# A quantised 3x3 convolution on normalised images: packed vectors, image 0 on two queues, another order of the front

**Profiler page.** How to read it: one execution, slowest core, us unless ns; L and a number is a source line. 1 busy time by engine, 2 the same in 40 slices (tenths; PEclk the granted TensorE clock), 3 DMA queues, 4 the chain that set the end, 5 groups by cost and what they waited for, 6 DMA issues and landing times.

```text
span 113.2 us, 2106 instructions; the slowest of 8 cores (110.9 to 113.2 us)
## 1 busy us (share of the span) xinstructions
PE 89.6 (79%) x650; PEld 63.5 (56%) x650; DVE 92.6 (82%) x122; ACT 70.9 (63%) x106; POOL 57.5 (51%) x50
## 2 busy tenths in 40 slices
PE   0000682933999999999999999999799999999970
PEld 0000662512674886668488658848684775757650
DVE  2317699799944599879999997999998899999792
ACT  0006704388356997899849789995957982934030
POOL 6509084899099101099697019999301400870700
PEclk9999998595579999999999999999999999999999
DMA  2869999992000200430042033004303300033074
GB/s 37 206 185 324 316 319 337 313 337 106 6 0 0 104 0 0 177 116 0 0 182 101 0 131 152 6 3 182 110 0 155 121 8 0 6 155 128 0 298 168
DMA packets 4618, 13.56 MB, mean 120 GB/s; under 512 B 1024, under 2 KB 1792, under 8 KB 4224
## 3 DMA queue, kind: packets, MB, share of 16 engines
q1 hardware_dynamic: 4032, 13.44, 34.1%
q10 hardware_dynamic: 576, 0.00, 0.3%
HBM read 7.01 MB, written 6.42 MB: 119 GB/s over the span
## 4 chain that ended last, share of the span: by engine, by line
PE 50%; DVE 13%; POOL 11%; issue 10%; DMA 9%; ACT 3%; SPq 1%; ACTq 0%; DVEq 0%; POOLq 0%
PE rows L868 26%; PE rows L912 12%; PE mid L899 12%; DMA xt<-in_x 9%; POOL pairs L388 4%; POOL pairs L385 3%; POOL rest L306 2%; DVE rest L748 2%; DVE wclip L727 2%; DVE shift L619 2%; ACT xn L482 2%; POOL scale L393 1%; DVE xn L625 1%; DVE stats L695 1%; DVE xt L796 1%
## 5 line engine op out<-in xcount | busy, mean ns | idle before, releaser
L868 PE MATMUL rows<-head,wT 128*128 128x280 f16 (+2 forms) x144 | 37.2, 295 | 4.8 <-DVE rest L748 3.8
L868 PE MATMUL rows<-rest,wT 128*128 128x280 f16 (+2 forms) x144 | 37.1, 295 | 0.0
L912 PE MATMUL rows<-phead,wF 128*128 128x280 f16 (+1 forms) x96 | 21.6, 272 | 0.0
L912 PE MATMUL rows<-prest,wF 128*128 128x280 f16 (+1 forms) x96 | 21.6, 272 | 0.0
L385 POOL TENSOR_TENSOR pairs<-xt 128x1008 f32<-128x1008 f32 x8 | 19.2, 2406 | 3.5 <-DMA xt<-in_x 3.5
L868 PEld LDWEIGHTS rows<-head,wT 128*128 128x128 f16 x144 | 14.6, 102 | 10.1 <-issue 5.8
L645 DVE SCALAR_TENSOR_TENSOR prest<-pairs,scale,phead 128x2016 f16<-128x2016 f32 x8 | 19.1, 2387 | 0.2 <-DVE ybias L759 0.2
L899 PE MATMUL mid<-phead,wF 128*128 128x504 f16 x48 | 18.1, 377 | 0.2 <-issue 0.2
L899 PE MATMUL mid<-prest,wF 128*128 128x504 f16 x48 | 18.1, 377 | 0.0
L500 ACT ACTIVATE phead<-pairs,scale 128x2016 f16<-128x2016 f32 x8 | 15.7, 1969 | 2.8 <-DVE pairs L638 2.8
L868 PEld LDWEIGHTS rows<-rest,wT 128*128 128x128 f16 x144 | 14.5, 101 | 4.2
(11 more groups left out here) (98 smaller groups left out, 135.0 us busy)
## 6 DMA issues: line engine op xcount, KB each, us to landing
xt<-in_x SPq DMA_DIRECT2D x3, 1568.0 KB, 16.4
out<-xt SPq DMA_DIRECT2D x7, 504.0 KB, 2.9
out<-xt SPq DMA_DIRECT2D x7, 280.0 KB, 2.3
xt<-in_x SPq DMA_DIRECT2D x3, 392.0 KB, 8.7
wraw<-in_L_conv_w SPq DMA_DIRECT2D x2, 288.0 KB, 4.3
out<-xt SPq DMA_DIRECT2D x2, 252.0 KB, 2.5
xt<-in_x SPq DMA_DIRECT2D x2, 196.0 KB, 9.4
out<-xt SPq DMA_DIRECT2D x1, 196.0 KB, 2.2
```

The costliest lines, as they stand in the source:

```text
L868: ins = pe.matmul(rows[u % 2][:, b, 0:r1 * W - r0 * W], wT[:, tap, :], part[:, e % 2, r0 + dy:r1 + dy, dx:dx + W], start=(tap == 0 and par ...
L912: ins = pe.matmul(to, wF[:, dx, m, :], part[:, 2 * p0 + odd:2 * p1 + odd - 1:2, dx:dx + W], start=(dx == 0 and n == 0), stop=(dx == 2 and ...
```

**Old kernel.**

- time, median of 3 (range): 113.67 us (113.5 to 124.71)
- profiled execution, span of the slowest core: 113.2 us
- spans of the 8 cores: 110.9 to 113.2 us
- busy share: PE, DVE, ACT, POOL: 79%, 82%, 63%, 51%
- PE busy in 36 to 60 us: 23.74 of 24 us
- image 0 and weights begin to load, first differences by GpSimd: 1.06 us, 14.62 us
- shift of image 0, first matmul of the first edge, first matmul of the first set: 20.91 us, 27.36 us, 34.20 us
- granted TensorE clock, mean of 20 to 24, 24 to 27.4, 27.4 to 36, 36 to 60 us: 0.71, 0.76, 0.70, 1.00
- chain that ended last, share of PE, DVE, POOL, DMA: 50%, 13%, 11%, 9%

**Task.**

```python
def _gn(v, G=32, eps=1e-05):            # x: (32, 128, 56, 56) float32
    g = v.reshape(B_, G, C_ // G, H_, W_)
    m = jnp.mean(g, axis=(2, 3, 4), keepdims=True)
    s = jnp.var(g, axis=(2, 3, 4), keepdims=True)
    return ((g - m) / jnp.sqrt(s + eps)).reshape(v.shape)

def conv(x, w, gamma, beta, mean, var):  # w: (128, 128, 3, 3)
    fact = gamma * jax.lax.rsqrt(var + EPS)
    ws = w * fact[:, None, None, None]
    delta = jnp.max(jnp.abs(ws), axis=(1, 2, 3), keepdims=True) / 127
    wq = clip(round(ws / delta), -128, 127) * delta
    y = conv_general_dilated(x, wq, (1, 1), [(1, 1), (1, 1)])
    bias = beta - mean * fact
    y = y + (round(bias / delta) * delta)[None, :, None, None]
    return jnp.where(y >= 0, y, 0.125 * y)

out = x + conv(_gn(x), w, gamma, beta, mean, var)
```

**Change tried.** The four vectors are stacked by the host into one array of 128 by 4 and come in one load on ScalarE's queue. The weights come in one load instead of two, image 0 in three (5, 2 and 1 of its 8 chunks) instead of five, the first of them on ScalarE's queue and the others on SyncE's. A small ScalarE activation stands ahead of the wait for the vectors. On VectorE the whole chain of the weights and the constants of the epilogue stand before the statistics, the clips after the fifth chunk, and the pair sums of the first set after the first rest. GpSimd starts the first differences when the first load of image 0 is in, and waits for the first rest before the differences of the second and third set. Six operations on one element each change their form.

```diff
-    LOADS = (2, 2, 2, 1, 1)
+    LOADS = (5, 2, 1)
...
+        def load_first(eng, n):
+            lo = sum(LOADS[:n]) * CROWS * W
+            hi = lo + LOADS[n] * CROWS * W
+            eng.dma_start(xt[:, 0, lo:hi], x_d[0, :, lo:hi]).then_inc(x0_in[n], 16)
...
         @block.sync
         def _(sp):
-            wv = w.rearrange("o i h w -> o (i h w)")
-            for n in range(2):
-                sp.dma_start(wraw[:, n * WHALF:(n + 1) * WHALF], wv[:, n * WHALF:(n + 1) * WHALF]).then_inc(w_in[n], 16)
-            for n, chunks in enumerate(LOADS):
-                lo = sum(LOADS[:n]) * CROWS * W
-                hi = lo + chunks * CROWS * W
-                sp.dma_start(xt[:, 0, lo:hi], x_d[0, :, lo:hi]).then_inc(x0_in[n], 16)
+            sp.dma_start(wraw[:, :], w.rearrange("o i h w -> o (i h w)")).then_inc(w_in, 16)
+            load_first(sp, 1)
+            load_first(sp, 2)
             for i in range(1, B):
                 sp.dma_start(xt[:, i, :], x_d[i, :, :]).then_inc(x_in[i - 1], 16)
             for u, (i, _) in enumerate(UNITS[:U - 2]):
...
             gp.affine_select(out=average[:, :, :], in_=average[:, :, :], compare_op=ALU.is_ge, fill=0.0, base=GSIZE - 1,
                              pattern=[[GSIZE, GROUPS], [0, GSIZE]], channel_multiplier=-1).then_inc(average_ok, 1)
 
+            gp.wait_ge(const_ok, 1)
             gp.wait_ge(prep, 1)
-            gp.wait_ge(const_ok, 1)
             gp.tensor_tensor(rsq[:, :], vareps[:, :], power[:, :], ALU.pow).then_inc(rsq_ok, 1)
 
             gp.wait_ge(combine_ok, 3)
...
                 i, _ = UNITS[u]
                 k = set_no(u)
                 lo, hi = rows_of(u)
-                image_loaded(gp, i)
+                if u == 1:
+                    gp.wait_ge(x0_in[0], 16)
+                else:
+                    image_loaded(gp, i)
                 if k >= RING:
 
                     gp.wait_ge(prest_ok, k - RING + 1)
...
 
             differences(1)
             group_scale(0)
+            gp.wait_ge(rest_ok, 1)
             differences(3)
             differences(5)
             for u in range(U):
...
 
         @block.scalar
         def _(act):
-            for n, (v, landed) in enumerate(((var, scale_in), (gamma, scale_in), (mean, shift_in), (beta, shift_in))):
-                act.dma_start(par[:, n:n + 1], v.rearrange("(c a) -> c a", a=1)).then_inc(landed, 16)
+            act.dma_start(par[:, :], affines).then_inc(par_in, 16)
+            load_first(act, 0)
+            act.wait_ge(eps_ok, 1)
+            act.activation(parts_of[:, 0, 0, 0:1], eps[:, :], ACT.Copy)
 
             def sums(i, part):
 
...
 
 
             act.wait_ge(prep, 2)
+            act.wait_ge(w_in, 16)
             for n in range(2):
-                act.wait_ge(w_in[n], 16)
                 act.activation(ws[:, n * WHALF:(n + 1) * WHALF], wraw[:, n * WHALF:(n + 1) * WHALF], ACT.Copy,
                                scale=fact[:, :]).then_inc(ws_ok, 1)
 
...
                 dve.tensor_scalar(centre[:, 0, :], gmean, -1.0, None, ALU.mult).then_inc(centre_ok, 1)
                 dve.tensor_scalar(centre2[:, 0, :], gmean, -2.0, None, ALU.mult).then_inc(centre_ok, 1)
                 dve.wait_ge(dev_ok, 1)
-                dve.scalar_tensor_tensor(spread[:, :], dev[:, :], dev[:, :], chan[:, 1:2], ALU.mult,
-                                         ALU.add).then_inc(spread_ok, 1)
+                dve.tensor_scalar(spread[:, :], dev[:, :], dev[:, :], chan[:, 1:2], ALU.mult,
+                                  ALU.add).then_inc(spread_ok, 1)
 
             def first_image_variance():
 
...
             def first_image_shift():
                 dve.wait_ge(scale_ok, 1)
                 dve.wait_ge(centre_ok, 2)
-                dve.tensor_tensor(shift[:, 0, :], centre[:, 0, :], scale[:, 0, :], ALU.mult).then_inc(shift_ok, 1)
+                dve.tensor_scalar(shift[:, 0, :], centre[:, 0, :], scale[:, 0, :], None, ALU.mult).then_inc(shift_ok, 1)
 
             def normalise(u):
 
...
                 dve.wait_ge(x0_in[next(m for m in range(len(LOADS)) if n < sum(LOADS[:m + 1]))], 16)
                 dve.bn_stats(stats[:, n, :], xt[:, 0, n * CROWS * W:(n + 1) * CROWS * W]).then_inc(bn_ok, 1)
 
-            dve.wait_ge(w_in[0], 16)
+            dve.wait_ge(par_in, 16)
+            dve.tensor_scalar(vareps[:, :], par[:, 0:1], BN_EPS, None, ALU.add).then_inc(prep, 1)
+            dve.wait_ge(rsq_ok, 1)
+            dve.tensor_scalar(fact[:, :], par[:, 1:2], rsq[:, :], None, ALU.mult).then_inc(prep, 1)
+            dve.wait_ge(w_in, 16)
             dve.tensor_reduce(amax[:, 0:1], wraw[:, 0:WHALF], AX.X, ALU.max, apply_absolute_value=True).then_inc(amax_ok, 1)
-            dve.wait_ge(scale_in, 32)
-            dve.tensor_scalar(vareps[:, :], par[:, 0:1], BN_EPS, None, ALU.add).then_inc(prep, 1)
-            dve.wait_ge(w_in[1], 16)
             dve.tensor_reduce(amax[:, 1:2], wraw[:, WHALF:], AX.X, ALU.max, apply_absolute_value=True).then_inc(amax_ok, 1)
-            dve.wait_ge(rsq_ok, 1)
-            dve.tensor_tensor(fact[:, :], par[:, 1:2], rsq[:, :], ALU.mult).then_inc(prep, 1)
-
+            dve.wait_ge(prep, 2)
             dve.wait_ge(amax_ok, 2)
-            dve.wait_ge(prep, 2)
             dve.tensor_scalar(amaxs[:, :], amax[:, :], fact[:, :], None, ALU.mult).then_inc(prep, 1)
-            chunk_stats(0)
             dve.wait_ge(prep, 3)
             dve.tensor_reduce(wmax[:, :], amaxs[:, :], AX.X, ALU.max, apply_absolute_value=True).then_inc(prep, 1)
-            chunk_stats(1)
             dve.wait_ge(prep, 4)
             dve.tensor_scalar(delta[:, :], wmax[:, :], 1.0 / QMAX, None, ALU.mult).then_inc(prep, 1)
-            chunk_stats(2)
             dve.wait_ge(prep, 5)
             dve.reciprocal(rdelta[:, :], delta[:, :]).then_inc(prep, 1)
-            for n in range(3, CHUNKS):
-                chunk_stats(n)
-            dve.wait_ge(bn_ok, CHUNKS)
-            dve.bn_aggr(chan[:, :], stats[:, :, :].rearrange("p b s -> p (b s)")).then_inc(chan_ok, 1)
+            dve.tensor_scalar(mfact[:, :], par[:, 2:3], fact[:, :], None, ALU.mult).then_inc(prep, 1)
+            dve.wait_ge(prep, 7)
+            step(8, dve.tensor_scalar(bias[:, :], par[:, 3:4], mfact[:, :], None, ALU.subtract))
+            step(9, dve.tensor_scalar(bstep[:, :], bias[:, :], rdelta[:, :], ROUND, ALU.mult, ALU.add))
+            step(10, dve.tensor_scalar(bint[:, :], bstep[:, :], ROUND, None, ALU.subtract))
+            dve.tensor_scalar(yscale[:, :], delta[:, :], BEND / LIFT, None, ALU.mult).then_inc(epi_ok, 1)
+            dve.tensor_scalar(fscale[:, :], delta[:, :], BEND / LIFT / 2.0, None, ALU.mult).then_inc(epi_ok, 1)
+            dve.tensor_scalar(nfscale[:, :], delta[:, :], -BEND / LIFT / 2.0, None, ALU.mult).then_inc(epi_ok, 1)
+            dve.tensor_scalar(ybias[:, :], bint[:, :], BEND, delta[:, :], ALU.mult, ALU.mult).then_inc(epi_ok, 1)
 
             def clip(n):
 
...
                 dve.tensor_scalar(wclip[:, half], wround[:, half], ROUND + QMAX, ROUND - QMAX - 1.0, ALU.min,
                                   ALU.max).then_inc(wclip_ok, 1)
 
+            for n in range(LOADS[0]):
+                chunk_stats(n)
             clip(0)
-
             clip(1)
+            for n in range(LOADS[0], CHUNKS):
+                chunk_stats(n)
+            dve.wait_ge(bn_ok, CHUNKS)
+            dve.bn_aggr(chan[:, :], stats[:, :, :].rearrange("p b s -> p (b s)")).then_inc(chan_ok, 1)
             first_image_spread()
-            dve.wait_ge(shift_in, 32)
-            dve.tensor_tensor(mfact[:, :], par[:, 2:3], fact[:, :], ALU.mult).then_inc(prep, 1)
-            pair_sums(1)
             first_image_variance()
-            dve.wait_ge(prep, 7)
-            step(8, dve.tensor_tensor(bias[:, :], par[:, 3:4], mfact[:, :], ALU.subtract))
-            dve.tensor_scalar(bstep[:, :], bias[:, :], rdelta[:, :], ROUND, ALU.mult, ALU.add).then_inc(prep, 1)
             first_image_shift()
 
             dve.wait_ge(border, 4)
...
                 dve.wait_ge(done[0], 1)
                 dve.tensor_tensor(edge_words(rest, 0)[:, r0:r1, :], xn[:, 0, r0 * W:r1 * W].rearrange("p (r w) -> p r w", w=W),
                                   edge_words(head, 0)[:, r0:r1, :], ALU.subtract).then_inc(done[1], 1)
-            dve.wait_ge(prep, 9)
-            dve.tensor_scalar(bint[:, :], bstep[:, :], ROUND, None, ALU.subtract).then_inc(prep, 1)
+            pair_sums(1)
             normalise(2)
             pair_sums(3)
-            dve.wait_ge(prep, 10)
-            dve.tensor_scalar(yscale[:, :], delta[:, :], BEND / LIFT, None, ALU.mult).then_inc(epi_ok, 1)
-            dve.tensor_scalar(fscale[:, :], delta[:, :], BEND / LIFT / 2.0, None, ALU.mult).then_inc(epi_ok, 1)
-            dve.tensor_scalar(nfscale[:, :], delta[:, :], -BEND / LIFT / 2.0, None, ALU.mult).then_inc(epi_ok, 1)
-
-            dve.scalar_tensor_tensor(ybias[:, :], bint[:, :], BEND, delta[:, :], ALU.mult, ALU.mult).then_inc(epi_ok, 1)
```

(14 more changed lines are left out.)

**Effect.** New time over old: 1.0243, so slower.

The changed kernel takes 116.81 us (median of 4, 116.08 to 117.76) beside 113.87 us before (median of 4, lowest 113.5): a ratio of 1.0243, 95% interval 1.0194 to 1.0293. It is slower by 2.9 us. In some executions the cores of one die run at a lower clock (the 124.71 us that end the range of before are one); from here on all times leave such executions out, so that for some runs only one or two are left, which is said.

What follows compares the result with a forecast made beforehand. TensorE's wait for its first operands, through image 0's loads, statistics and VectorE's work, was taken as the bound. Gains of 4.7, 1.0 and 0.5 us less 1.7 us of costs gave 4.5 us: 109.2 us, range 107.2 to 111.6.

Steps and rivals of the forecast that it cites:

- The shift, first normalisation and first rest shrink: VectorE between shift and first matmul: with GpSimd's later differences held back, the three operations shorten, gaining 4.7 us.
- The clips, 3.12 us before, may lose a microsecond: VectorE's two weight clips, ahead of the last statistics: about 1.0 us gained, since GpSimd's first differences start earlier.
- The weight chain goes into the time in which VectorE waits for loads: VectorE's front: moving the weight chain up and loading the vectors together uses load-waiting time, gaining about 0.5 us.
- Waiting for one large load of image 0: Image 0's statistics: five chunks wait for one large load, a cost of 0.5 us.
- The head of the first edge waits for weight copies: Start of the first edge's matmuls: weight copies no longer finish early, a cost of 0.7 us.
- The second set's pieces and the bottom edge's difference behind the held work: These pieces and this difference queue behind GpSimd's held differences, a cost of 0.5 us.
- TensorE's start carries to the end: TensorE, busy for 23.74 of 24 us from 36 to 60 us, should carry its earlier start to the end.
- The first 7.00 us of matmuls stay as slow as they are: TensorE's first matmuls: assumed to keep their slow 7.00 us after the change.
- The way to a worse result that the prediction named: Large load on ScalarE's queue lands 2 us later, GpSimd's held differences delay the bottom edge another 2 us: 113.5 us.

**Why the prediction was wrong.**

109.2 us (107.2 to 111.6) was forecast; it is 116.81, from 113.87 before. **The main cause: the new order of VectorE's front delays the statistics of image 0.** With that order alone put back, all else of the change kept, the kernel takes 114.27 us, which gives back 2.5 of the 2.9 us. On the mean core nearly all of it is the clips of the weights, which stand ahead of the last three chunks: moved behind the statistics alone, they give the mean core back 2.0 us (113.2 to 111.2) of the 2.3 that the whole order gives.

That explains the loss. The gain that was forecast is missing for a second reason. Most of it was to come from holding GpSimd's later differences back until the first rest is done (4.7 us), and that wait alone, put into the kernel before, gave 0.3 us, not clear of nothing: the first matmul came 3.6 us earlier, and the first set, which bounds what follows, only 2.0.

Point by point:

- *The shift, first normalisation and first rest shrink from 2.14, 1.43 and 2.38 us to 0.15, 0.6 and 0.5.* Right: 0.21, 0.60 and 0.47 us. From the start of the shift to the first matmul it is 2.6 us on the mean core instead of 6.5.
- *The clips, 3.12 us before, may lose a microsecond by coming before the last statistics.* This step failed. They did become shorter (1.5 us on the mean core), but not by their new place: behind the aggregate they took 0.76 us, since GpSimd's first differences, which now begin earlier, were over. There they fit into the 1.2 us in which VectorE waits for TensorE's group average in any case. In the kernel before they did not fit, and put the next step off by 2.0 us. Ahead of the last chunks all of their time delays the aggregate, by 1.5 us on the mean core, while the shift follows the aggregate 1.7 us sooner than before. So the step brought 0.2 us in place of the 1.0 counted, and left where they were the clips would have brought 1.7. An operation's length was counted where its place was what mattered.
- *The weight chain goes into the time in which VectorE waits for loads, worth 0.5 us.* It takes 5.2 us and can't begin before the vectors are in, at 5.9 to 8.8 us, so on six of eight cores it ends 0.3 to 0.8 us after the large load is in. This step failed too. The first chunk came at 11.1 to 14.0 us instead of 8.5 to 9.7, but mostly by the large load: at 12.2 us on the mean core, at 12.0 with the old order behind the same load, at 9.9 with the new order and the old loads. No run shows a gain from it.
- *Waiting for one large load of image 0 costs 0.5 us.* At the aggregate it costs 1.5 us on the mean core (16.1 us with the old order and the new loads, 14.6 before). In time it is about the 0.5 us counted, as the clips are short there: the old order with the new loads, the packed vectors and GpSimd's wait takes 114.27 us, GpSimd's wait alone in the kernel before 113.79. With the new order the loads cost more: put back there, they bring 116.81 down to 114.87 (one execution).
- *The head of the first edge waits for weight copies, 0.7 us.* The size was right on the slowest core, and of no weight: the first half of the rest was done at 24.73 us and TensorE, still busy with matmuls on the weights, came to the first edge at 25.40. It stood still for 4.6 us later.
- *The second set's pieces and the bottom edge's difference behind the held work cost 0.5 us.* The work that pays is another and the size is off by far: the second normalisation, the second pair sums and the first set's rest grew from 0.59, 0.73 and 2.32 us to 2.61, 1.74 and 4.37, together by 5.1 us, ahead of the first set. With GpSimd held until that rest was done, they took 0.60, 0.74 and 2.32 us and the kernel 115.28, as TensorE then waited 2.3 us for GpSimd farther on. So the wait moves the collision of the two engines instead of removing it: alone in the kernel before it gave 113.79 against 114.05 us.
- *TensorE's start carries to the end.* It did not. The first matmul came 2.5 us earlier on the mean core, the first set 0.1 us earlier. TensorE stood still between them for 4.6 us on the slowest core. It is the first set's start, not the first edge's, that was bound, and it was hidden before because the first edge's matmuls took 7.00 us.
- *The first 7.00 us of matmuls stay as slow as they are.* They ran at the full clock and took 4.5 us, and so brought only a longer wait. After it the twelve matmuls that open the set took 4.36 us instead of the 2.75 before. These 1.6 us are on the path, where the slow matmuls before it were partly slack. Filling the gap may keep the clock: with 30 small matmuls in it, it was kept on the two cores where 1.74 and 1.78 us of waiting were left (2.75 us for the twelve), and fell on the six where 2.36 to 2.93 us were. What that is worth over a whole kernel stays open.
- *The spread over the cores* was not in the sum. 1.1 of the 2.8 us are there. From the group average ahead of the bottom edge to the end every core of the changed kernel takes the same 73.2 to 73.5 us, so the spread is made ahead of it, by the loads and by the clock. With the weights in two loads the vectors landed after 3.2 to 3.5 us on all cores, so it is the weights' single load that makes their landing uneven. The first set then started within 1.2 us on all cores instead of 2.7, but the twelve matmuls, 4.1 to 5.2 us long, spread the group average over 2.2 us again; the second half of the weights landed 7.5 us after issue on core 0, and two executions took 115.93 and 117.17 us.

The way to a worse result that the prediction named, a large load that lands 2 us later than the last chunk did, is not what happened: with the change it landed 9.2 to 11.9 us after its issue at 1.5 us, at 10.7 to 13.4 us. Before, GpSimd's first differences, which waited for the last piece, began at 13.3 to 14.6 us. The large load was late only because nothing of it could be used earlier.

No run undid the packing of the vectors or the small ScalarE activation by itself.

The Trainium skill, page "SBUF — State Buffer", section "SBUF: two separate sides", says that VectorE and GpSimd share a port pair as "an exclusive lock, not a bandwidth split", for VectorE's operations in a two-port mode or with two inputs in SBUF, and that the one that comes second blocks for the whole instruction of the other. The trace agrees: the normalisation of 0.60 us took 2.61 us when GpSimd had started an operation of 2.51 us 0.24 us earlier, and ended 0.34 us behind it. By that rule a hold can only choose which VectorE work is hit. With GpSimd's wait alone in the kernel before, the second pair sums took 2.83 us and the first set's rest 4.19, where the shift, the first normalisation and the first rest had been hit.

**What to carry to other kernels.**

Ask of every reordering what the engine would be doing in the place that is left. The wait for the group average could hold 1.2 us of clips at no cost; as soon as they were short enough to fit, their length counted in full ahead of the chain and not at all in the wait. A contended operation that is held back should be followed to where it lands; if the next consumer's work is there, little is gained. Where the metric is the slowest core, put nothing that varies from core to core, such as a load that all else waits for, at the head of the only queue: with the whole weight chain ahead of the statistics and the clips behind them, the slowest core lay 3.0 us over the mean, with the old order 1.9.

**What the runs showed of the hardware.**

- A load of 2 KB lands with a large one. The vectors landed within 0.4 us of the weights' single load of 576 KB on every core (7.7 and 7.5 us after issue on the slowest core, 4.7 and 4.6 on core 0), although it was on another queue, and with the image on either queue; in the other runs with that load they came up to 0.9 us behind it. Behind a weights' load of 288 KB they landed after 3.2 to 3.5 us. The Trainium skill, page "DMA: Bandwidth & Descriptors", section "Queues, rings and completion order", says that the increment of the semaphore lands only after every earlier write of that DMA engine, across its queues. This would give what is seen; no run here shows the order of the writes themselves.
- The form of an operation on one element decides whether GpSimd stops it. As a multiply of two tensors the shift took 2.13 us, with GpSimd's differences started 0.2 us before; as an operation on one tensor with a scalar from memory it took 0.21 us beside the same differences (begun at 21.85 us, the shift at 22.06), in the changed kernel without GpSimd's wait. The next operation, the normalisation, was then the one that waited, 2.13 us. With the old order put back, a SCALAR_TENSOR_TENSOR on one element took 1.02 us beside a difference of GpSimd, and the TENSOR_SCALARs just ahead of it, beside the same difference, 0.14 us each.
- The clock after the gap differs from core to core. After waits of 3.7 to 4.9 us the twelve matmuls took 4.0 to 5.2 us on seven cores and 2.74 on one, whose wait was 3.74 us; another had a wait of 3.71 us and took 5.20. The length of the wait does not decide it alone: with GpSimd's wait alone in the kernel before, cores with waits of 3.44 and 3.46 us kept the full clock (2.75 us), and one with 2.81 lost it (4.30 us). With the 30 small matmuls in the gap it was lost after waits of 2.36 to 2.93 us and kept after 1.74 and 1.78.
